# Mode mixing of a Fourier layer: images streamed six times, turns by pairs of images

**Profiler page.** One profiled execution on the slowest core, in us unless ns is written; L12 is line 12 of the kernel. 1 busy time (PEld: TensorE's weight loads), 2 busy tenths in 40 slices (PEclk: granted clock), 3 DMA queues, 4 the chain that ended last, 5 costly groups with the idle time before them and its releaser, 6 DMA issues. The chain is left out here.

```text
span 6568.8 us, 148845 instructions
## 1 busy us (share of the span) xinstructions
PE 5325.3 (81%) x62782; PEld 3258.8 (50%) x62782; DVE 3341.7 (51%) x4638; ACT 3600.9 (55%) x6044; POOL 262.2 (4%) x37
## 2 busy tenths in 40 slices
PE   4887987888788788788698788859999997568576
PEld 2672764675475466367276366523333332246322
DVE  6657566666656666665755666520000001666555
ACT  2646456465645555564645646546666665335343
POOL 0000000000000000000000000000000000000000
PEclk8888889789888888888888988989999999789799
DMA  2110110110110110101011010010000000020000
GB/s 86 42 56 30 60 57 31 45 45 27 60 59 27 60 52 35 60 31 56 31 60 57 31 59 33 25 34 2 2 2 2 2 2 1 1 31 4 1 1 15
DMA packets 47335, 215.58 MB, mean 33 GB/s; under 512 B 38112, under 2 KB 40352, under 8 KB 41120
## 3 DMA queue, kind: packets, MB, share of 16 engines
q1 hardware_dynamic: 46560, 204.39, 8.3%
HBM read 198.66 MB, written 6.98 MB: 31 GB/s over the span
## 5 line engine op out<-in xcount | busy, mean ns | idle before, releaser
L1010 ACT ACTIVATE E<-att_ps 128x512 f32<-128x512 f32 x1278 | 750.3, 593 | 343.6 <-PE att_ps L961 343.4
L357 PE MATMUL PS<-SQ,tab 128*128 128x512 f32 x1280 | 754.0, 680 | 179.3 <-ACT SQ L516 97.6
L455 PE MATMUL PS<-tab,TT 96*128 96x128 f32 x4096 | 791.3, 274 | 0.0
L454 PE MATMUL PS<-Z,conv_now 128*128 128x128 f32 x4096 | 790.1, 274 | 0.0
L454 PEld LDWEIGHTS PS<-Z,conv_now 128*128 128x128 f32 x4096 | 650.5, 190 | 200.1 <-issue 192.4
L973 PE MATMUL att_ps<-E,XB 64*64 64x512 f32 x5112 | 719.8, 603 | 25.0 <-ACT E L1010 17.8
L961 PE MATMUL att_ps<-queries,XP 64*64 64x512 f32 x5112 | 719.7, 592 | 23.6 <-issue 11.4
L579 DVE SCALAR_TENSOR_TENSOR Z<-PS,vecs_now,RS 128x512 f32<-128x512 f32 x640 | 478.4, 747 | 501.5 <-ACT RS L520 500.2
L455 PEld LDWEIGHTS PS<-tab,TT 96*128 96x128 f32 x4096 | 620.0, 191 | 0.0
L516 ACT ACTIVATE SQ<-PS,vecs_now 128x512 f32<-128x512 f32 x640 | 434.2, 681 | 253.5 <-PE PS L455 204.9
L291 ACT COPY Y<-PS 128x288 f32<-128x288 f32 x64 | 41.2, 643 | 881.4 <-PE PS L415 881.4
(11 more groups left out here) (246 smaller groups left out, 7376.7 us busy)
## 6 DMA issues: line engine op xcount, KB each, us to landing
WS<-in_spec SPq DMA_DIRECT2D x32, 4608.0 KB, 14.5
ZW<-in_pix SPq DMA_DIRECT2D x9, 4096.0 KB, 13.4
tpr<-in_tokprm SPq DMA_DIRECT2D x1, 2939.0 KB, 9.4
att<-XP SPq DMA_DIRECT2D x9, 256.0 KB, 4.0
mha_v<-att SPq DMA_DIRECT2D x8, 288.0 KB, 9.6
result<-H SPq DMA_DIRECT2D x1, 2240.0 KB, 12.0
hid<-in_txt SPq DMA_DIRECT2D x4, 308.0 KB, 3.9
hid<-TT SPq DMA_DIRECT2D x64, 16.0 KB
```

The costliest lines, as they stand in the source:

```text
L357: pe.matmul(PS[:, YB + v % VB, :], t("mean"), SQ[:, v % YB, :], start=True, stop=True).then_inc(var_done, 1)
L454: pe.matmul(block, conv[:, :], pixels(ZT, c)[:, HBLK * k:HBLK * k + HBLK, :], start=True, stop=False)
L455: mm = pe.matmul(block, TT[0:HBLK * KRI, g, 4 * j + k, :], table, start=False, stop=True)
L1010: act.activation(E[:, j % 4, :], ps[:, j % 4, :], ACT.Exp, accum_out=SUM[:, j, bass.ds(n, 1)]).then_inc(weighed, 1)
```

**Old kernel.**

- Time, median of 3 runs: 6594.41 us (6585.97 to 6605.61)
- Profiled execution, its own time: 6570.55 us
- Its span: 6568.8 us
- Mean granted clock of TensorE: 0.887
- TensorE matmul busy (PE): 5325.3 us, 81%
- TensorE weight load busy (PEld): 3258.8 us, 50%
- VectorE busy (DVE): 3341.7 us, 51%
- ScalarE busy (ACT): 3600.9 us, 55%
- Matmuls of the mixing, L415: 18432 records, 436.4 us busy, 51.3 us idle before them
- Matmuls of L423: 1536 records, 247.3 us busy

**Computes.**

```python
def spectral_conv(x, w1, w2):
    b, c, h, w = x.shape
    x_ft = jnp.fft.rfft2(x)
    out_ft = jnp.zeros((b, w1.shape[1], h, w // 2 + 1), dtype=x_ft.dtype)
    out_ft = out_ft.at[:, :, :M1, :M2].set(jnp.einsum('bixy,ioxy->boxy', x_ft[:, :, :M1, :M2], w1))
    out_ft = out_ft.at[:, :, -M1:, :M2].set(jnp.einsum('bixy,ioxy->boxy', x_ft[:, :, -M1:, :M2], w2))
    return jnp.fft.irfft2(out_ft, s=(h, w))
...
for i in range(LAYERS):
    x1 = spectral_conv(h, w1, w2)
    x2 = jnp.einsum('bchw,oc->bohw', h, conv_w[i]) + conv_b[i][None, :, None, None]
    h = x1 + x2
    ...
    h = layer_norm(h, ln_g[i], ln_b[i])
    if i < LAYERS - 1:
        h = gelu(h)
```

**Patch.** Each matmul of the mixing reads its eight columns six times over, by a broadcast, and writes 48 columns: its own eight and the 40 behind them, which the matmuls of later modes write again. The order of VectorE's transposes into `U` goes by pairs of images in place of channel groups, the waits of the transform along h follow it, and the banks of that transform change so that a pair of images has neighbouring banks.

```diff
+        REPEAT = 6
...
-            return 4 * half + 2 * g + img // 2, HALF_KY * CH * (img % 2)
+            return 4 * half + 2 * (img // 2) + g, HALF_KY * CH * (img % 2)
+
+        U_ORDER = ((0, 0), (0, 1), (1, 0), (1, 1), (0, 2), (0, 3), (1, 2), (1, 3))
+        U_READY = (3, 4, 7, 8)
...
-                            pe.wait_ge(u_kept, it * 8 + TILE_IMG + img + 1)
+                            pe.wait_ge(u_kept, it * 8 + U_READY[img])
...
-                                    mm = pe.matmul(PS[to, 2 * part + st, at:at + OCT], WS[rows, MODES * ky + kx, :], MB[rows, ky, :, kx], start=True, stop=True)
+                                    result = PS[to, 2 * part + st, at:at + REPEAT * OCT].rearrange("p (r b) -> p r b", b=OCT)
+                                    images = MB[rows, ky, :, kx].unsqueeze(1).broadcast_to([2 * CH, REPEAT, OCT])
+                                    mm = pe.matmul(result, WS[rows, MODES * ky + kx, :], images, start=True, stop=True)
...
-                for group in range(GROUPS):
-                    for img in range(TILE_IMG):
-                        dve.wait_ge(u_mm, it * 8 + TILE_IMG * group + img + 1)
-                        frm = PS[:, 4 * group + img, :].rearrange("p (h c) -> p c h", h=32)
-                        dve.transpose(U[:, img, KEPT_CH * group:KEPT_CH * (group + 1), :], frm).then_inc(u_kept, 1)
+                for group, img in U_ORDER:
+                    dve.wait_ge(u_mm, it * 8 + TILE_IMG * group + img + 1)
+                    frm = PS[:, 4 * group + img, :].rearrange("p (h c) -> p c h", h=32)
+                    dve.transpose(U[:, img, KEPT_CH * group:KEPT_CH * (group + 1), :], frm).then_inc(u_kept, 1)
...
-                            frm = PS[:, bank + 2 * g, 0:2 * HALF_KY * CH].rearrange("p (b c k) -> p b k c", b=2, c=CH)
+                            frm = PS[:, bank + g, 0:2 * HALF_KY * CH].rearrange("p (b c k) -> p b k c", b=2, c=CH)
```

**Effect.** The kernel now needs 1.4% less time.

The changed kernel takes 6507.22 us (median of 4 runs, 6496.62 to 6514.85) against 6600.01 us of the kernel before on the same chip: a ratio of 0.9862, 95% interval 0.9844 to 0.9881, or 93 us less. The profiled execution took 6496.62 us, its span is 6494.8 us, and the mean granted clock rose from 0.887 to 0.931.

What follows compares the result with a forecast made beforehand. The prediction took TensorE alone to set the mixing's time, with VectorE and ScalarE waiting on it. Per step 3.4 + 2 - 1 = 4.4 us, times 32 steps 141 us, gave 6450 us, range 6395 to 6570.

Steps and rivals of the forecast that it cites:

- The clock stays at its upper level: In the mode mixing: six times the columns keep TensorE streaming, so the granted clock, 0.50 in the second part, stays up.
- The transform behind saves about 2 us: In the transform right after the mixing: its head, 17 records in 3.48 us at clock 0.50, speeds up, saving about 2 us.
- The second part shrinks to the first's 5.8 us, saving 3.4: In the mixing: the second 288 records, 9.2 us at clock 0.50, take 5.8 us like the first 288, saving 3.4 us.
- 8.5 ns for the added columns if four quadrants overlap, most of it hidden behind the loads, 1 us a step showing: In the mixing: 40 added columns cost 8.5 ns per record, mostly hidden behind weight loads; 1 us per step is lost.
- The turns by pairs count nothing: In the transform before the mixing: first image starts after three transposes, not five, but the third still waits for seven; nothing gained.
- The strongest way to slower, 6820 us: In the mixing: clock falls anyway and added columns do not hide, 7 us per step, 6820 us; slower overall had chance 0.12.

**Why the prediction was right in direction and range, and too large.**

The forecast was 6450 us (6395 to 6570), 4.4 us less in each of the 32 layer steps; measured were 6507.22 us and 2.55 us a step.

**The main cause.** The change gains because TensorE's clock stays at 2.4 GHz (granted 1.00) when the mixing ends, where it had been at 1.2 GHz (0.50). The inverse transform right behind the mixing, from its first matmul to the next transform's, falls from 9.02 to 6.97 us a step, 65.5 us over 32 steps, of the 81 us by which the 32 steps got shorter from mixing and transforms together. The mixing itself gained nothing: 15.17 us a step before, 15.25 after. With the columns repeated and the old turns the kernel took 6529.78 us against 6598.65 of the kernel before, and the transform behind the mixing 7.02 us a step; with the turns by pairs alone they were 6574.29 and 8.97; with both, 6507.22 and 6.97.

**"The clock stays at its upper level": right.** It was at 0.50 in the mixing of all 32 steps before, and of two after. The head of the transform behind ran 17 records in 3.48 us before and 29 in 2.98 after.

**"The transform behind saves about 2 us": right.** 2.05 us a step measured.

**"The second part shrinks to the first's 5.8 us, saving 3.4": this is the step that failed, and it held 109 of the 141 us forecast.** It took the first part's 5.8 us, 20 ns a record, as what the mixing needs at full clock. But this held a wait of 1.17 us, in which TensorE did nothing. The two waits of that step before, behind its first 199 records:

```profile
245.91 2.57 PE L415 MATMUL PS<-MB,WS 64*64 64x8 f32 x127 [1.17 <-issue]
249.39 7.21 PE L415 MATMUL PS<-MB,WS 64*64 64x8 f32 x250 [0.91 <-issue]
```

The step was a favourable one, too: over the 32 steps before, the first 288 records took 6.7 us and the others 8.4. The first 199 records of the step had their instructions at hand. Behind them the mixing waits for instructions: they come in transfers of 16 KB (45 GB/s in a slice of 0.37 us in the rows below), 256 instructions by the count of a load and a matmul for each of the 128 records between gaps, and the transfers started 3.54 us apart (median) in the mixing before and 3.56 after. Waits of over 0.3 us ended about 2.4 us after a transfer's start in both, and the next transfer started about 1.1 us later. The mixing of one step before, and then after, as GB/s of all DMA in 40 slices and the instruction queue's packets, MB and share:

```profile
GB/s 0 0 0 0 0 45 0 0 0 0 0 0 0 0 45 0 0 0 0 0 0 0 0 0 45 0 0 0 0 0 0 0 0 0 45 0 0 0 0 0
...
q8 instruction: 4, 0.07, 1.8%
```

```profile
GB/s 0 0 0 0 0 45 0 0 0 0 0 0 0 0 0 45 0 0 0 0 0 0 0 0 45 0 0 0 0 0 0 0 0 0 45 0 0 0 0 0
...
q8 instruction: 4, 0.07, 1.8%
```

3.54 us for 128 records is 27.7 ns a record, and at half clock the old records took 26.7 ns. So behind the first records the lower clock had cost little, and the upper clock could give little back. Three runs show it. With 40 columns in place of 48 and the clock at 1.00, records came 3.5 ns closer and the mixing of the same step took 14.91 us against 14.63, the time having turned into gaps; with 80 columns, 36.8 ns a record, the gaps vanished, the transfers came only every 4.56 us, and the kernel took 6707.37 us. With 32 columns the clock held in four mixings, and the three of them during which no images were loaded took 13.5 us; steps without such a load took 14.83 before and 14.81 with 48 columns. The upper clock with narrow columns is thus worth about 1.3 us of the 3.4, and the width that holds the clock in nearly all steps used it up. On these blocks the Trainium skill, "Runtime: NRT & Kernel Launch", section "Instruction fetch mechanics", has the same 16 KiB and 256 instructions, but says that the cost of crossing a block is mostly hidden. The trace agrees on the size and not on the cost: 2.14 us of gaps a step before, up to 3.99 us with 32 columns.

**"8.5 ns for the added columns if four quadrants overlap, most of it hidden behind the loads, 1 us a step showing": near in size, wrong in the reason.** At full clock a record took 14.6 ns with 8 or 24 columns, 23.3 with 48 and 36.8 with 80: from 48 to 80 that is 0.42 ns a column. A record of a matmul over the whole array takes 109 ns for 128 columns, 0.85 ns a column. That is as if two matmuls at a time overlapped, not four, and from 8 to 48 columns the records grew by 8.7 ns: nothing hid behind the loads at that width, and over 576 records it is 5.0 us. The Trainium skill, "TensorE: Matmul & The Clock Gate", section "Part 3: Packing small matmuls — row/col tiling", says that a weight load overlaps matmuls in flight only if their row groups differ; here neighbours two by two share their rows, which fits, but no run changed their order. Most of this cost was paid out of the waits for instructions: from 32 to 48 columns the records took 4.1 us more and the mixing, with the clock up and no image load, 1.3 us more. That about 1 us showed, as forecast, is luck.

**"The turns by pairs count nothing": wrong.** The reason given was that the third transpose would wait for TensorE's last group along w. That was read from a step in which this group ran at lower clock, 3.76 us; at full clock it takes 2.42 us, and the eight transposes then run in 4.90 us without a stop. The stretch from that group to the mixing fell from 11.25 to 10.67 us a step. In steps at full clock throughout it took 10.47 us before (13 steps) and 10.23 after (22), so the order itself is worth 0.24 us. The rest is again the clock: before, TensorE was at 0.50 in some of the transform along h in 13 steps, in the changed kernel in 3, with the repeat and the old turns in 22. Where only that last group ran at the lower clock, the reason given was sound, and the new order was slower: 11.21 us before (6 steps), 11.62 after (7). By the medians the turns alone are worth 24 us, and 23 us on top of the repeat; by the intervals of the ratios that is good to about 10 and 20 us.

**The strongest way to slower, 6820 us, did not come.** The clock fell in only two of the 32 mixings, and the added columns, though they did not hide behind the loads, mostly took the place of waits.

**The sum.** Forecast were 3.4 + 2 - 1 = 4.4 us a step; measured were -0.08 in the mixing, 2.05 behind it and 0.58 ahead of it, 2.55 in all, times 32 about 81 us. That the time came within the range is owed to the range's width: with nothing from the mixing, the 2 us behind it alone give about 6530 us. The profiled spans differ by 74 us, since other stages were some 8 us longer; the medians differ by 93, since the execution that was profiled before, 6570.55 us, was some 30 us under its median. What makes executions differ so was not traced.

**What stays open.** No mixing had both the clock up to its end and records of 14.6 ns, so how long it would take with its instructions at hand was not measured; fewer instructions per mode weren't tried. Whether the thin columns or the gaps behind them bring the clock down was not separated by a run of its own. Before, it fell in 7 of the 32 mixings while the first records still ran, ahead of any gap. In the changed kernel it fell in two, both while images were loaded. A gap and such a load were not enough in this step of the changed kernel, in which the clock was 1.00 throughout, first by the timeline, then by the stretch (busy us and records of PE, clock, DMA share, GB/s):

```profile
432.14 4.88 PE L421 MATMUL PS<-MB,WS 64*64 64x48 f32 x199
437.99 3.24 PE L421 MATMUL PS<-MB,WS 64*64 64x48 f32 x127 [0.97 <-issue]
```

```profile
432.14:448.40 16.26, 14.12 (x578) 1.00 0.23 97
```

**What to carry to other kernels.**

When a stage looks slow because the clock fell in it, ask first what else would set its pace at full clock: many short matmuls can be waiting for their instructions, and then the clock gives back its time mostly in the stage behind. Look for waits put down to "issue" at equal counts of instructions, and for equal intervals between transfers of the instruction queue; where the two agreed here, most of the added work was paid out of those waits, and records that came closer gained little. Read the effect of a new order from several steps, at both levels of the clock, since an order that breaks up an idle stretch of TensorE can gain by the clock as well as by its own waits.

**What the runs showed of the hardware that was not expected.**

- Instructions reached TensorE in blocks of 16 KB, 3.53 to 3.66 us apart (medians of seven kernels) while it waited for them: a wait ended 2.4 to 2.6 us after a transfer had started, and the next transfer started 1.1 us behind that (medians). So the 576 records of a mixing, 1152 loads and matmuls, took 15.0 to 15.6 us a step in all seven kernels of 8 to 48 columns.
- In the steps in which 4 MB of images were loaded, part of it during the mixing, the mixing took 16.19 us before (8 steps) against 14.83 in the other 24, and 16.59 against 14.81 in the changed kernel.
- Matmuls in four quadrants of 64x64 cost 0.42 ns a column, as if two overlapped, and below that a record took 14.6 ns with 8 and with 24 columns alike.
- At 1.2 GHz a record took 26.5 to 26.7 ns with 8 to 48 columns alike, near the 27.7 ns at which instructions came, so that the lower clock cost the mixing far less than its factor of two.
